# Two 64-key attention blocks: the subtraction of the minimum on GpSimd, and a new order on VectorE and ScalarE

### Which function is being tuned?

```python
# L1_attn (alibi)
scores = jnp.einsum('bhqd,bhkd->bhqk', q, k) / jnp.sqrt(jnp.float32(d))
scores = scores + slopes[None, :, None, None] * dist[None, None]
attn = jax.nn.softmax(scores, axis=-1)
ctx = jnp.einsum('bhqk,bhkd->bhqd', attn, v)
...
# L1_ffn (moe), its own attention
scores = jnp.einsum('bqhd,bkhd->bhqk', q, k) / np.sqrt(HD).astype(np.float32)
scores = jnp.where(causal[None, None], scores, jnp.finfo(scores.dtype).min)
attn = jax.nn.softmax(scores, axis=-1)
ctx = jnp.einsum('bhqk,bhkd->bqhd', attn, v).reshape(b, s, H * HD)
```

### What was edited?

The subtraction of the minimum moves from VectorE to GpSimd, one per unit. The addition of the output bias to `x`, one GpSimd instruction before, is cut into 8, each behind a subtraction. Scaling and minimum become two functions. VectorE's order is now: division of u-1, scaling of u+1, keeping of the heads of u-1, minimum of u+1. ScalarE copies the turned halves of u ahead of the exponents of u+1. TensorE's program is the same.

```diff
             @block.gpsimd
             def _(pool):
-                if out_bias is not None:
-                    nc.gpsimd.tensor_tensor(core.x[:], core.x[:], out_bias[:].unsqueeze(1).to_broadcast([P, TILES, DIM]), ALU.add)
+                for u in range(UNITS):
+                    pool.wait_ge(minima_ready, u + 1)
+                    nc.gpsimd.tensor_tensor(logits[u % 2][:, GROUP_HEADS:], logits[u % 2][:, GROUP_HEADS:],
+                                            minima[u % 2][:, GROUP_HEADS:].unsqueeze(2).to_broadcast([P, GROUP_HEADS, SEQ]),
+                                            ALU.subtract).then_inc(shifted, 1)
+                    if out_bias is not None:
+                        nc.gpsimd.tensor_tensor(core.x[:, u], core.x[:, u], out_bias[:], ALU.add)
...
                         bias[:].rearrange("p h k -> p (h k)"), ALU.mult, ALU.subtract).then_inc(logits_ready, 1)
+
+                def minimum(u):
                     dve.wait_ge(logits_ready, u + 1)
                     nc.vector.tensor_reduce(minima[u % 2][:], logits[u % 2][:], AX, ALU.min).then_inc(minima_ready, 1)
-                    dve.wait_ge(minima_ready, u + 1)
-                    nc.vector.tensor_tensor(logits[u % 2][:, GROUP_HEADS:], logits[u % 2][:, GROUP_HEADS:],
-                                            minima[u % 2][:, GROUP_HEADS:].unsqueeze(2).to_broadcast([P, GROUP_HEADS, SEQ]),
-                                            ALU.subtract).then_inc(shifted, 1)
...
-                negate(0)
-                for u in range(UNITS):
+                for u in range(2):
+                    negate(u)
+                    minimum(u)
+                for u in range(1, UNITS):
+                    divide(u - 1)
                     if u + 1 < UNITS:
                         negate(u + 1)
-                    if u > 0:
-                        divide(u - 1)
-                        keep_heads(u - 1)
+                    keep_heads(u - 1)
+                    if u + 1 < UNITS:
+                        minimum(u + 1)
                 divide(UNITS - 1)
                 keep_heads(UNITS - 1)
...
                 exp(0)
                 for u in range(UNITS):
+                    move_turned(u)
                     if u + 1 < UNITS:
                         exp(u + 1)
-                    move_turned(u)
```

### Where does the old version spend its time?

How to read it: one execution, slowest core, us unless ns; L and a number is a source line. 1 busy time by engine, 2 the same in 40 slices (tenths; PEclk the granted TensorE clock), 3 DMA queues, 4 the chain that set the end, 5 groups by cost and what they waited for, 6 DMA issues and landing times. The chain is left out here.

```text
span 2260.3 us, 40898 instructions
## 1 busy us (share of the span) xinstructions
PE 2105.6 (93%) x16434; PEld 1459.4 (65%) x16434; DVE 1308.8 (58%) x2298; ACT 998.2 (44%) x1870; POOL 332.9 (15%) x376
## 2 busy tenths in 40 slices
PE   7999999999999988999998899969999998896895
PEld 4777777777777764555554688835555545545795
DVE  4666566666665655555553344467777753766554
ACT  2555555555555553343433111126666664425121
POOL 3322232222222300000000000050000001000331
PEclk9999999999999999999999999979999999798898
DMA  8777777777777731000000322141112101114212
GB/s 246 174 172 183 180 186 168 181 182 170 171 172 183 165 85 36 6 12 6 7 1 0 131 94 94 39 115 25 34 29 36 26 14 41 41 20 183 102 47 80
DMA packets 103371, 216.85 MB, mean 96 GB/s; under 512 B 58640, under 2 KB 68112, under 8 KB 97808
## 3 DMA queue, kind: packets, MB, share of 16 engines
q1 hardware_dynamic: 99872, 205.39, 36.7%
q0 software_dynamic: 2208, 6.03, 0.9%
q10 hardware_dynamic: 1104, 2.82, 0.5%
HBM read 91.76 MB, written 15.20 MB: 47 GB/s over the span
## 5 line engine op out<-in xcount | busy, mean ns | idle before, releaser
L1189 DVE TENSOR_REDUCE L_xattn_maxima<-L_xattn_scores 128x1 f32<-128x800 f32 (+1 forms) x256 | 253.8, 991 | 204.1 <-PE L_xattn_scores L1100 203.4
L1267 ACT ACTIVATE L_xattn_probs_t<-L_xattn_turned 128x640 f32<-128x640 f32 (+1 forms) x256 | 220.9, 863 | 229.9 <-PE L_xattn_turned L1112 229.9
L2169 DVE TENSOR_REDUCE shared_half_maxima<-shared_ring 128x1 f32<-128x578 f32 (+1 forms) x251 | 244.3, 990 | 90.9 <-PE shared_ring L2075 87.9
L1279 ACT ACTIVATE L_xattn_probs<-L_xattn_scores,L_xattn_maxima 128x800 f32<-128x800 f32 (+1 forms) x256 | 235.7, 926 | 119.3 <-DVE L_xattn_maxima L1192 119.3
L2249 ACT ACTIVATE shared_exps<-shared_scores 128x512 f32<-128x512 f32 (+1 forms) x416 | 225.7, 594 | 123.6 <-PE shared_scores L2096 123.0
L1112 PEld LDWEIGHTS L_xattn_turned<-ident,L_xattn_probs 128*128 128x128 f32 x1664 | 188.6, 141 | 80.5 <-issue 64.0
L1112 PE MATMUL L_xattn_turned<-ident,L_xattn_probs 128*128 128x128 f32 x1664 | 228.0, 275 | 10.6 <-ACT L_xattn_probs_t L1267 8.6
L1100 PE MATMUL L_xattn_scores<-L_xattn_k_stack,L_xattn_q_stack 128*128 128x400 f32 (+1 forms) x512 | 156.9, 387 | 9.3 <-DMA L_xattn_k_stack<-L_xattn_k_part 4.9
L2096 PE MATMUL shared_scores<-shared_q,shared_k 128*128 128x512 f32 (+1 forms) x416 | 154.5, 449 | 0.2
L2075 PE MATMUL shared_ring<-shared_k,shared_q 128*128 128x512 f32 x502 | 135.4, 368 | 11.9 <-DMA shared_q<-q_scratch 7.4
L698 POOL CAST cross_k_part<-L_xattn_k_part 128x400 fp32r<-128x400 f32 (+1 forms) x128 | 66.3, 518 | 465.3 <-DVE L_xattn_k_part L772 465.3
(11 more groups left out here) (410 smaller groups left out, 3471.5 us busy)
## 6 DMA issues: line engine op xcount, KB each, us to landing
L_xattn_k_stack<-cross_k_part SPq DMA_DIRECT2D x252, 200.2 KB, 4.2
L_xattn_k_stack<-L_xattn_k_part SPq DMA_DIRECT2D x252, 200.2 KB, 4.4
L_xattn_ctx<-in_ctx_t SPq DMA_DIRECT2D x8, 1602.0 KB, 8.2
ffn_task<-in_ffn_task SPq DMA_DIRECT2D x12, 1024.0 KB, 5.1
cross_ctx<-in_ctx_t SPq DMA_DIRECT2D x7, 1602.0 KB, 8.0
experts_w_in<-in_expert_in SPq DMA_DIRECT2D x8, 1024.0 KB, 11.9
shared_k<-k_scratch SPq DMA_DIRECT2D x64, 100.1 KB, 3.3
k_scratch<-L_xattn_shared_part SPq DMA_DIRECT2D x128, 32.0 KB, 1.7
```

The source lines that it names most:

```text
L1189: nc.vector.reduce_max(maxima[n % 2][:, half:half + 1], cols, axis=AX).then_inc(halves_maxed, 1)
L1267: nc.scalar.activation(probs_t[:, t:t + m, p * P:(p + 1) * P], turned_tiles[:, 0:m, :], ACT.Copy).then_inc(turned_moved, 1)
L1279: nc.scalar.activation(probs[n % 2][:, lo:hi], half_scores[half], ACT.Exp, bias=maxima[n % 2][:, 2:3], scale=SCALE, accum_out=sums[n // GR ...
L2169: nc.vector.reduce_max(half_maxima[:, n, half:half + 1], found[:, 0:HALF_STARTS[half + 1] - HALF_STARTS[half]], axis=AX).then_inc(ring_max ...
```

### How fast was the old version?

| | us |
|---|---|
| median of 3 runs | 2266.72 |
| profiled execution, its own time | 2262.16 |
| its span | 2260.3 |
| first and last scaling of the alibi block start | 1916.1, 1947.3 |
| first and last scaling of the moe_attn block start | 2020.2, 2050.4 |

### Did it help?

About level: a run takes 0.18% more time than it did.

The changed kernel took 2267.03 us (median of 19 runs, 2261.32 to 2272.17) against 2264.02 us of the kernel before in the same session (19 runs, 2254.05 to 2266.91). The medians lie 3.0 us apart. The ratio is 1.0018, 95% interval 1.0009 to 1.0026, which is about 4 us (2 to 6): the changed kernel is slightly slower.

A forecast was written before the change was run, and what follows sets the result against it. With TensorE and VectorE nearly full, the new order's loop was to set the unit: +3.5 and -3.5 us, net 0 to +1 a block, 1 to 2 in all on 2,266.72. Forecast 2268 us, 8 in 10 between 2259 and 2277.

The forecast's parts named there:

- 0 to 1 us each: Two attention blocks: +3.5 us in the steady part and -3.5 us at the end, net 0 to +1 us a block.
- The ring of 5.35 us for the steady unit: Steady unit: minimum, exponents, half turn, turned heads, kept heads to next minimum, now spanning one unit: about 5.35 us against 4.88.
- 0.45 us more for each of six units: Steady part of each block: 0.45 us longer for each of six units, part of +3.5 us a block.
- the first interval: Start of a block: about 0.7 us more once, where the exponents of unit 1 wait behind a copy.
- The gain at the end: Block end: copy and weighing done earlier, only half a turn of 1.97 us behind the exponents: -3.5 us a block.
- the subtraction is hidden on GpSimd: Each unit: GpSimd needs about 1.1 us for the subtraction, hidden in 2.02 us of the eight single-head exponents.
- would give up to 0.5 us a unit: VectorE, each unit: removing the subtraction and the wait of the scaling would alone save up to 0.5 us.
- The half clock in the steady part: TensorE gaps bring half clock, turn 1.97 not 1.09 us: some 15 us more a block, 2296 us; slower by over 0.5%: 0.10.

### Why was the prediction right about the outcome and wrong about the sizes?

The forecast was 2268 us, a change of 1 to 2 us that stays within 0.5%. Measured: 2267.03 against 2264.02 us, ratio 1.0018 (1.0009 to 1.0026). The kernel is slower by 3 to 4 us, within 0.5%. The rise was two to three times the forecast one, and the blocks were further off: 0 to 1 us each was forecast, and they grew by 2.92 and 3.74 us. That 2268 lies within 1 us of the measured time is partly luck. It was counted from 2266.72 us, the median of three runs, and 19 runs of the same kernel gave 2264.02 us.

**The main cause.** VectorE's new order puts the scaling and the minimum of the next unit behind the division and the keeping of the heads of the unit before the present one. The kept heads are turned on TensorE behind the turn of the present unit, which waits for its exponents. So the minimum of one unit waits for the exponents of the one before, where there was a whole unit of slack. With VectorE's order alone undone, and the subtraction on GpSimd and ScalarE's order kept, the unit fell from 5.28 and 5.09 us to 4.20, the blocks from 48.92 and 47.27 us to 40.64 and 40.66, and the kernel took 2253.04 us (0.9957 of before, 0.9940 to 0.9974). The opposite test agrees: with ScalarE's new order and the subtraction on VectorE in both kernels, VectorE's new order made the blocks 4.11 and 3.80 us longer. With VectorE's new order left in place, and TensorE made to turn the heads ahead of the unit's turn and to weigh ahead of the next scores, the unit was 4.57 us and the kernel took 2254.94 us.

**The ring of 5.35 us for the steady unit**, from minimum over exponents, half a turn, turned heads and kept heads to the next minimum, was right: 5.28 us measured in alibi, +0.40 us a unit where +0.45 was said. It rested on adding up what follows one another on four engines, from the trace of the kernel before, instead of on busy shares. The same new order closes a second ring, through scaling, scores, weighing and division, which the prediction did not name; it is 5.05 us long, as taking the minimum ahead of the keeping showed, and so stayed hidden behind the first.

**The step that failed: "0.45 us more for each of six units" took all of them as steady.** Before, the exponents of units 1 and 2 were 3.40 us apart in alibi, since VectorE could scale ahead while the pipeline filled; changed, 5.98 us. That interval alone cost 2.58 us. With VectorE's order alone undone it was 3.98 us, so 2.00 us of this is VectorE's order, in which the scaling of unit 2 waits for the division of unit 0; ScalarE's order alone gave 3.99 us and makes the rest. The interval ahead of the last unit came out at 6.27 us against 4.88. Of these 1.39 us, 0.40 is the steady ring; the other 0.99 lies in the ring's two links on TensorE, second half of the turn and turned heads, which ran at a granted clock of 0.50 after TensorE had idled through most of 1950 to 1952 us. With 0.59 us for the first interval (0.7 forecast), 0.13 and three times 0.40, that is +5.9 us in alibi where +3.5 was said (the forecast's own terms add to 3.4).

**The gain at the end** was named rightly and sized too high: 3.5 us a block forecast, 2.98 us in alibi (12.24 to 9.26) and 1.89 us in moe_attn (10.77 to 8.88). The forecast left half a turn, 0.98 us, behind the last exponents; in both blocks the last turn ended 1.50 us behind them. It was also read from the alibi block and applied to both: in moe_attn the last weighing took 1.12 us before and 1.91 us at half clock after. In alibi 5.9 less 3.0 is the 2.9 us of the block. The forecast's gain and loss cancelled each other, so its 0 to 1 us a block had no term of its own.

**That the subtraction is hidden on GpSimd** held: about 1.1 us was said, 1.04 us measured, inside the 2.02 us of the first exponents. With it put back on VectorE within the new order, the blocks stayed at 48.89 and 47.25 us. The Trainium skill ("GPSIMD Engine Reference", section 3.1) calls a two-input operation 1.96 times slower on GpSimd than on VectorE at 2,048 elements; here the subtraction at 512 took 1.04 against 0.69 us, 1.5 times. **That alone it "would give up to 0.5 us a unit"** held in the order of before and was sized low for alibi: with the subtraction alone moved, the unit went from 4.88 us to between 4.19 and 4.43 us, and the kernel took 2252.61 us (0.9958, 0.9942 to 0.9974).

**The half clock in the steady part**, the forecast's way to a slower kernel, did not come: the granted clock was 1.00 until 1950 us, with TensorE idle for 0.96 us ahead of each unit's turn.

The blocks of the two profiles differ by 6.7 us together and the timed runs by 3 to 4. In all six changed kernels with several runs the median is lower than the blocks say, by 0.8 to 4.8 us. The untouched part ahead of the first block ended up to 10 us apart between single executions (first scaling from 1909.2 to 1919.2 us), so no cause can be read out of this, and it stays open.

### What carries over to other kernels?

When instructions of an engine change places, follow the new order around once: from an instruction through the other engines and their own orders back to the same instruction of the next unit, and add the durations. The longest ring that spans one unit sets the unit's length, whatever the busy shares; breaking it can be as cheap as two exchanges in the order of another engine (2267 to 2255 us here). Then price the filling and the draining of the pipeline by their own rows, since with 8 units the second interval and the last one added 4.0 us to the alibi block, and the three steady ones 1.2 us.

### What did the runs show that was not expected?

- Two rings lay 0.2 us apart in alibi, and 0.04 us in moe_attn. With the one through the minimum cut by taking the minimum ahead of the keeping, the alibi unit fell only from 5.28 to 5.05 us, where the ring from scaling over scores, weighing and division to the next scaling held it.
- With VectorE's order undone, TensorE's four pieces in a unit are recorded with durations of 1.94, 1.12, 1.09 and 0.42 us, 4.57 together, but they repeat every 4.20 us without a wait: in the record, whose matmul ends are modelled, neighbouring groups overlap by about 0.1 us at each of four borders. A floor taken from the sum of the durations was too high by 0.37 us here.
- The bias addition on GpSimd cost 4.53 us as one instruction of 2,048 elements and 5.8 us as eight of 256 (0.72 us each), off the critical path in both forms.
